# Sparse attention on one core: sums of the 32 best, of rows and of squares on ScalarE, four buffers for scores and best

## The edit

The three steps of the sum and the two of the moments leave VectorE, all but the reciprocal. ScalarE adds up the 32 best in one pass with a running sum, GpSimd adds 1e-10 (`bound`, in front of the product `select`). ScalarE also adds up each row of the residual, GpSimd makes the negative mean of it, and ScalarE sums the squares of the row less its mean; GpSimd works out variance, root and shift from that, in one small step more than before. Scores and best have four buffers, so that the copy of a tile's scores waits for the product three tiles back, not two. The last tiles' sums move into the start of the feed-forward in the same way.

```diff
-        scores = sb("scores", [P, 3, SEQ])
+        scores = sb("scores", [P, 4, SEQ])
         keptT = sb("keptT", [P, NC, P])
-        best = sb("best32", [P, 2, TOPK])
+        best = sb("best32", [P, 4, TOPK])
...
                 def search(t, r):
                     if r == 0:
                         dve.wait_ge(scores_in, t + 1)
+                        if t >= 4:
+                            dve.wait_ge(summed, t * 2 - 7)
                     else:
...
+                def share_of(t):
+                    dve.wait_ge(summed, t * 2 + 2)
+                    if t >= 2:
+                        dve.wait_ge(out_free, t - 1)
+                    nc.vector.reciprocal(share[:, t % 2:t % 2 + 1], total[:, t % 2:t % 2 + 1]).then_inc(shared, 1)
...
-                    if t in (0, 2):
-
-                        moments(NT - 2 + t // 2, 0)
-                        moments(NT - 2 + t // 2, 1)
...
                 def slot(t):
                     for r in range(2):
                         search(t, r)
-                        if r == 0 and t >= 2:
-                            total_of(t - 2, 2)
                         if t >= 1:
                             search(t - 1, r + 2)
-                        if r == 1 and t >= 3:
-                            moments(t - 3, 1)
+                        if r == 1 and t >= 2:
+                            share_of(t - 2)
                         remove(t, r)
                         if t >= 1:
-                            if r == 1:
-                                total_of(t - 1, 0)
                             remove(t - 1, r + 2)
-                            if r == 1:
-                                total_of(t - 1, 1)
-                        if r == 0 and t >= 3:
-                            moments(t - 3, 0)
...
                     search(last, 2)
...
-                    moments(last - 2, 0)
...
-                    moments(last - 2, 1)
+                    share_of(last - 1)
                     round_x(0, 4)
-                    total_of(last, 0)
                     remove(last, 3)
-                    round_x(0, 5)
-                    round_x(0, 6)
-                    total_of(last, 1)
...
-                        if part == 0:
-                            total_of(last, 2)
+                    share_of(last)
...
+                def centre_attended(t):
+                    pool.wait_ge(rows_summed, t + 1)
+                    pool.wait_ge(attended, t)
+                    nc.gpsimd.tensor_tensor(off_mean[:, :], row_sum[:, :], minus_part[:, :], ALU.mult).then_inc(centred, 1)
+
                 def spread_attended(t):
-                    pool.wait_ge(mv_done, t + 1)
-                    pool.wait_ge(attended, t)
-                    nc.gpsimd.tensor_tensor(vare3[:, :], mv3[:, 1:2], eps[:, :], ALU.add).then_inc(ln3_step, 1)
-                    nc.gpsimd.tensor_tensor(shift3[:, :], mv3[:, 0:1], minus_one[:, :], ALU.mult).then_inc(ln3_step, 1)
+                    pool.wait_ge(squared, t + 1)
+                    pool.wait_ge(centred, t + 1)
+                    nc.gpsimd.tensor_tensor(vare3[:, :], square_sum[:, :], part_of[:, :], ALU.mult).then_inc(ln3_step, 1)
+                    pool.wait_ge(ln3_step, t * 3 + 1)
+                    nc.gpsimd.tensor_tensor(vare3[:, :], vare3[:, :], eps[:, :], ALU.add).then_inc(ln3_step, 1)
                     pool.wait_ge(ln3_step, t * 3 + 2)
                     nc.gpsimd.tensor_tensor(rstd3[:, :], vare3[:, :], g.neg_half[:, 0:1],
                                             ALU.pow).then_inc(ln3_step, 1)
                     pool.wait_ge(ln3_step, t * 3 + 3)
-                    nc.gpsimd.tensor_tensor(shift3[:, :], shift3[:, :], rstd3[:, :], ALU.mult).then_inc(shift3_done, 1)
+                    nc.gpsimd.tensor_tensor(shift3[:, :], off_mean[:, :], rstd3[:, :], ALU.mult).then_inc(shift3_done, 1)
+
+                def bound(t):
+                    pool.wait_ge(summed, t * 2 + 1)
+                    mine = total[:, t % 2:t % 2 + 1]
+                    nc.gpsimd.tensor_tensor(mine, mine, small[:, :], ALU.add).then_inc(summed, 1)
 
...
                         residual(t - 3)
+                    bound(t - 2)
                     select(t - 2)
                     if t >= 3:
+                        centre_attended(t - 3)
                         spread_attended(t - 3)
+                bound(NT - 1)
                 select(NT - 1)
                 residual(NT - 2)
+                centre_attended(NT - 2)
                 spread_attended(NT - 2)
...
                     if t == 2:
+                        centre_attended(NT - 1)
                         spread_attended(NT - 1)
...
-                    if t >= 3:
-                        act.wait_ge(selected, t - 2)
-                    nc.scalar.copy(scores[:, t % 3, :], score_ps[t % 2][:, :]).then_inc(scores_in, 1)
+                    if t >= 4:
+                        act.wait_ge(selected, t - 3)
+                    nc.scalar.copy(scores[:, t % 4, :], score_ps[t % 2][:, :]).then_inc(scores_in, 1)
...
+                def total_of(t):
+                    act.wait_ge(found[t % 2], t // 2 * ROUNDS + ROUNDS)
+                    act.wait_ge(summed, t * 2)
+                    if t >= 2:
+                        act.wait_ge(shared, t - 1)
+                    nc.scalar.activation(best_copy[:, :], best[:, t % 4, :], ACT.Identity,
+                                         accum_out=total[:, t % 2:t % 2 + 1]).then_inc(summed, 1)
+
+                def add_up(t):
+                    act.wait_ge(added, t + 1)
+                    if t:
+                        act.wait_ge(centred, t)
+                        act.wait_ge(squared, t)
+                    nc.scalar.activation(squares3[:, :], pre3[:, :], ACT.Identity,
+                                         accum_out=row_sum[:, :]).then_inc(rows_summed, 1)
+
+                def add_squares(t):
+                    act.wait_ge(centred, t + 1)
+                    act.wait_ge(rows_summed, t + 1)
+                    if t:
+                        act.wait_ge(ln3_step, t * 3)
+                    nc.scalar.activation(squares3[:, :], pre3[:, :], ACT.Square, bias=off_mean[:, :],
+                                         accum_out=square_sum[:, :]).then_inc(squared, 1)
...
                 def slot(t):
                     if t >= 2:
+                        total_of(t - 2)
                         mark(t - 2)
                     if t + 1 < NT:
                         keep_scores(t + 1)
+                    if t >= 3:
+                        add_up(t - 3)
                     if t >= 2:
                         turn(t - 2)
                     if t >= 3:
+                        add_squares(t - 3)
                         normalise_attended(t - 3)
                     if t >= 2:
                         weighed_share(t - 2)
...
+                    total_of(NT - 2)
                     mark(NT - 2)
+                    add_up(NT - 3)
                     size_x(0)
                     turn(NT - 2)
+                    total_of(NT - 1)
                     mark(NT - 1)
+                    add_squares(NT - 3)
                     normalise_attended(NT - 3)
                     size_x(1)
                     weighed_share(NT - 2)
                     keep_x(0, 0)
+                    add_up(NT - 2)
...
+                        add_squares(NT - 2)
...
                         weighed_share(NT - 1)
+                    if t == 2:
+                        add_up(NT - 1)
                     if t == 3:
+                        add_squares(NT - 1)
```

More of the change, by code:

```diff
@@ L1845, in stage_attention_and_ffn @@
         left = sb("scores_left", [P, 3, SEQ])
-        scores = sb("scores", [P, 3, SEQ])
+        scores = sb("scores", [P, 4, SEQ])
         keptT = sb("keptT", [P, NC, P])
-        best = sb("best32", [P, 2, TOPK])
+        best = sb("best32", [P, 4, TOPK])
         total, share = sb("total", [P, 2]), sb("share1", [P, 2])
         weighed, pre3 = sb("weighed", [P, DM]), sb("pre3", [P, DM])
-        stats3, mv3 = sb("stats3", [P, 6]), sb("mv3", [P, 2])
+        squares3, row_sum, off_mean, square_sum = sb("squares3", [P, DM]), sb("row_sum", [P, 1]), sb("off_mean", [P, 1]), sb("square_sum", [P, 1])
+        best_copy = sb("best_copy", [P, TOPK])
         vare3, rstd3, shift3 = sb("vare3", [P, 1]), sb("rstd3", [P, 1]), sb("shift3", [P, 1])
-        minus_one, eps = sb("minus_one", [P, 1]), sb("eps3", [P, 1])
+        minus_one, eps, small = sb("minus_one", [P, 1]), sb("eps3", [P, 1]), sb("small3", [P, 1])
+        minus_part, part_of = sb("minus_part", [P, 1]), sb("part_of", [P, 1])
         with ExitStack() as banks:
@@ L1881, in stage_attention_and_ffn @@
         summed, shared, added = sem("summed3"), sem("shared3"), sem("added3")
-        stats_done, mv_done = sem("stats_done3"), sem("mv_done3")
+        rows_summed, centred, squared = sem("rows_summed"), sem("centred3"), sem("squared3")
```

(33 more changed lines are left out.)

## The computation

```python
scores = jnp.einsum('bqe,bke->bqk', q, k)
topk_vals, topk_idx = jax.lax.top_k(scores, TOP_K)          # TOP_K = 32
sparse_scores = jnp.zeros_like(scores).at[b_idx, s_idx, topk_idx].set(topk_vals)
denom = sparse_scores.sum(axis=-1, keepdims=True) + 1e-10
attn = sparse_scores / denom
out = jnp.einsum('bqk,bke->bqe', attn, v)
x = _layernorm(x + out)        # (x - mean) / sqrt(var + 1e-5)
```

## Baseline

| | |
|---|---|
| median of 3 runs | 1959.07 us (1955.89 to 1960.31) |
| the profiled execution, its time | 1955.96 us |
| its span | 1954.1 us |
| sparse attention at its steady pace | from about 1345 to 1648 us of the span |
| busy, whole span | PE 90%, PEld 75%, DVE 71%, POOL 58%, ACT 42% |
| DVE, start of one tile's first MAX8 to that of the next (1438.91 to 1448.80) | 9.89 us |
| ACT, one pass over 128x32 (another stage, eight of them) | 229 ns |
| feed-forward on PE, from one tile's gate product to the next (1733.75 to 1742.35) | 8.6 us |

### Profiler output for the unedited kernel

One profiled execution on the slowest core, in us unless ns is written; L12 is line 12 of the kernel. 1 busy time (PEld: TensorE's weight loads), 2 busy tenths in 40 slices (PEclk: granted clock), 3 DMA queues, 4 the chain that ended last, 5 costly groups with the idle time before them and its releaser, 6 DMA issues. The chain is left out here.

```text
span 1954.1 us, 31437 instructions
## 1 busy us (share of the span) xinstructions
PE 1752.3 (90%) x11034; PEld 1471.1 (75%) x11034; DVE 1379.9 (71%) x2909; ACT 822.7 (42%) x1372; POOL 1128.3 (58%) x883
## 2 busy tenths in 40 slices
PE   5999999999549999999999999498888886999997
PEld 3788777887449999999999999385555555666665
DVE  4676677766626666666667633576999999888884
ACT  4332333322136666666666511263444443344332
POOL 2444435644558889889889711111444444788886
PEclk9999999999769999999999999699999998999999
DMA  2001101110175665665665695320000000000000
GB/s 92 12 23 44 34 22 34 44 34 30 53 230 203 204 205 196 201 216 192 201 218 199 203 359 201 119 76 1 1 1 1 1 1 1 1 11 23 12 22 22
DMA packets 54014, 182.72 MB, mean 94 GB/s; under 512 B 7606, under 2 KB 27702, under 8 KB 38550
## 3 DMA queue, kind: packets, MB, share of 16 engines
q1 hardware_dynamic: 47430, 163.58, 24.9%
q0 software_dynamic: 6480, 17.83, 2.5%
HBM read 158.04 MB, written 23.35 MB: 93 GB/s over the span
## 5 line engine op out<-in xcount | busy, mean ns | idle before, releaser
L1530 POOL TENSOR_TENSOR up_lo<-up_raw,up_hi 128x1024 fp32r<-128x1024 f32 x124 | 293.3, 2394 | 9.4 <-ACT up_hi L1337 9.4
L1469 DVE SCALAR_TENSOR_TENSOR silu<-tanh,gate_ps 128x512 f32<-128x512 f32 x124 | 85.3, 688 | 135.4 <-ACT tanh L1383 135.4
L1247 PE MATMUL up_ps<-x_hi,up_hi 128*128 128x256 f32 x496 | 146.3, 295 | 8.8 <-DVE h_lo L1422 6.4
L1337 ACT CAST up_hi<-up_raw 128x1024 fp32r<-128x1024 f32 x124 | 131.2, 1060 | 35.1 <-DMA up_raw<-in_gupT 35.1
L1247 PE MATMUL gate_ps<-x_hi,up_hi 128*128 128x256 f32 x496 | 139.5, 281 | 6.7 <-issue 6.7
L1537 POOL TENSOR_TENSOR down_lo<-down_raw,down_hi 128x2048 fp32r<-128x2048 f32 x31 | 143.3, 4623 | 0.8
L1265 PE MATMUL y_ps<-down_hi,h_hi 128*128 128x256 f32 x496 | 142.3, 287 | 0.0
L1249 PE MATMUL up_ps<-x_lo,up_hi 128*128 128x256 f32 x496 | 140.8, 284 | 0.0
L1249 PE MATMUL gate_ps<-x_lo,up_hi 128*128 128x256 f32 x496 | 140.3, 283 | 0.0
L1250 PE MATMUL up_ps<-x_hi,up_lo 128*128 128x256 f32 x496 | 139.9, 282 | 0.0
L1267 PE MATMUL y_ps<-down_lo,h_hi 128*128 128x256 f32 x496 | 139.9, 282 | 0.0
(11 more groups left out here) (368 smaller groups left out, 5305.3 us busy)
## 6 DMA issues: line engine op xcount, KB each, us to landing
up_raw<-in_gupT SPq DMA_DIRECT2D x68, 1024.0 KB, 5.4
down_raw<-in_downT SPq DMA_DIRECT2D x34, 1024.0 KB, 4.8
y_back<-by_token SPq DMA_DIRECT2D x8, 1024.0 KB, 5.4
xs<-dispatch SPq DMA_DIRECT2D x31, 260.0 KB, 2.8
up_one<-in_gupT SPq DMA_DIRECT2D x6, 1024.0 KB, 6.7
up_two<-in_gupT SPq DMA_DIRECT2D x6, 1024.0 KB, 7.1
xT<-in_xT SPq DMA_DIRECT2D x8, 512.0 KB, 3.6
xin<-in_x SPq DMA_DIRECT2D x8, 512.0 KB, 3.7
```

Of the source, the lines that this page charges most:

```text
L1247: nc.tensor.matmul(out, up_hi[:, m, cols], x_hi[:, d, :], start=(d == 0), stop=False)
L1337: nc.scalar.copy(up_hi[:, n * G:(n + 1) * G, :], up_raw[:, n * G * PIECE:(n + 1) * G * PIECE].rearrange("p (m n) -> p m n", m=G)).then_inc ...
L1530: nc.gpsimd.tensor_tensor(up_lo[:, tiles, :], up_raw[:, n * G * PIECE:(n + 1) * G * PIECE].rearrange("p (m n) -> p m n", m=G), up_hi[:, ti ...
```

## Expected

VectorE, at 9.89 us a tile, was taken to bound the sparse attention. 17.4 us gained, less some 2 for the second loop and up to 1 at the feed-forward: 1959 less about 15, 1944 us, 8 in 10 between 1938 and 1955.

## Timing with the edit

About level: a run takes 0.28% less time than it did.

| | before | after |
|---|---|---|
| median | 1958.36 us (1955.76 to 1961.31, 15 runs) | 1952.81 us (1950.75 to 1955.94, 15 runs) |
| ratio to before, 95% interval | | 0.9972 (0.9964 to 0.9980) |
| span of the profiled execution | 1954.1 us | 1950.3 us |
| DVE busy in the span | 1379.9 us | 1362.9 us |
| ACT busy in the span | 822.7 us | 858.7 us |

What follows compares the result with a forecast made beforehand.

Steps and rivals of the forecast that it cites:

- The forecast's own terms (17.4 less 2 less 1): Sparse attention: 17.4 us off VectorE over 30 tiles, some 2 us lost to the second loop, up to 1 at the feed-forward.
- VectorE bounds the stretch before and loses 0.58 us of its 9.89 a tile: Steady stretch of the sparse attention: VectorE, busy 50 of 50 us, sheds small steps of 0.58 us, leaving 9.31 a tile.
- The second loop (mask, product, turning, weighing, share, next mask): Sparse attention: loop at 9.41 us behind VectorE, plus about 0.2 for the sum, less about 0.4, so about 9.2, or 9.5.
- give back 0.4 us: Second loop: the fourth buffer lets the scores' copy run during the product, not after it, saving about 0.4 us.
- The gain counts for 30 tiles from 9.89 us each: Steady stretch: VectorE's 0.58 us a tile, from 9.89 to 9.31, counted over 30 tiles as 17.4 us.
- The start of the feed-forward loses up to 1 us: Feed-forward's start: waits a little longer for the last tile's squares on GpSimd, up to 1 us.
- The strongest way to the other side: Second loop: dear running sums on ScalarE or a norm behind the weighing exceed 9.89 us by 0.2 a tile; about 1965 us.

## Review

### Why the prediction had the direction right and the size wrong

The kernel became 5.5 us faster (1958.4 to 1952.8 us, ratio 0.9972, interval 0.9964 to 0.9980), where 15 us were forecast. **The main cause: the change moved the limit of the sparse attention from VectorE to a ring of ScalarE, GpSimd and TensorE (mask, product, turning, weighing, share, sum, next mask), which goes round in 9.37 us a tile, and in 9.72 in the twelve tiles that also turn a weight, so that of 9.89 us a tile only 0.52 and 0.17 were gained; and the new sum of the 32 best itself stands in this ring.** Three measurements show it. With the sum moved out of the ring, to where ScalarE waits for TensorE anyway, the ring took 9.15 and 9.51 us and the kernel 1946.7 us, 6.1 less than the change. With another pass of the same size put into the ring the kernel took 1959.7 us, and the gain was gone. The same extra pass in the kernel before, where VectorE's 9.89 us set the pace, left that kernel at 1958.9 us, beside 1959.1 without it.

The ring is not all of the shortfall. The forecast's own terms (17.4 less 2 less 1) come to 14.4 us, and the two profiled executions differ by 3.8, so 10.6 us are missing between them: 5.4 in tiles 1 to 28, of which the ring's longer pace makes 3.7, 2.9 in the last three tiles, where the ring set the pace before and after, 1.0 ahead of tile 1 and 1.3 at the end of the span.

The steps one by one:

- *VectorE bounds the stretch before and loses 0.58 us of its 9.89 a tile.* Right in the main: it came to 9.34 us where 9.31 were expected. It is busy for 50 of 50 us after the change too, but its part of the chain that ended last fell from 13% to 1% of the span. It ran some 6 us ahead of the ring; then its reciprocal, which needs the sum out of the ring, held it at the ring's 9.37 us a tile, and at the handover to the feed-forward it waited 11.5 us.
- *The second loop (mask, product, turning, weighing, share, next mask) comes to about 9.2 us, and 9.5 with a weight, so VectorE remains the limit in the tiles without one.* This is the step that failed, by the size of a term. It was right that the sum costs the loop 0.2 us (0.21 measured from its start to the start of the mask). But letting the scores' copy run early, by the fourth buffer, was to give back 0.4 us, a figure that none of the forecast's rows shows, and it gave 0.26: from the start of the product to the first weighing product it took 4.10 us before and 3.84 after. The copies of the turned tile now wait for TensorE itself, which delivers the first half 0.70 us after it begins to turn (1566.97 to 1567.67 us). So the loop was 0.17 to 0.22 us longer than expected, in every tile, which put it above VectorE's 9.34 in all of them, by 0.03 us without a weight and by 0.38 with one.
- *The gain counts for 30 tiles from 9.89 us each.* Also too much. The product of the kernel before started every 9.84 us in the mean from tile 1 to tile 28, since its first tiles ran at the loop's 9.41, and the last three tiles waited for the loop before and after. Tiles 1 to 28 gained 8.26 us in the profiled executions (265.60 to 257.34).
- *The start of the feed-forward loses up to 1 us.* It did, 0.95 us: TensorE waited 1.06 us for ScalarE, which stood before the last tile's squares and norm; the kernel before has no such wait.
- *Not foreseen: the last tiles of the ring.* With no more scores to make, TensorE idles 4.2 us ahead of each turning there, the granted clock was 0.66 to 0.83 in stretches of 10 us, and sixteen weighing products took up to 5.56 us against 3.69. The kernel before had the same (up to 4.92 us); from tile 28 to tile 30 the change lost 1.2 us, and that, like the 1.3 us at the end of the span, was not tried apart and stays open.

The part of the change that the forecast rightly leaned on was the fourth buffer. With three buffers again, and all the rest of the change, the kernel took 1972.9 us, 14 more than before: the scores' copy and the pass over the residual's rows then stand ahead of the copies of the turned tile, and the ring takes 10.01 us a tile.

The strongest way to the other side was that running sums far dearer than a plain pass, or a norm that ends behind the weighing, push the loop over 9.89 us. Neither happened in the change: the sum cost 0.21 us, and behind the norm the share still waited 0.82 us for TensorE. A loop that becomes longer than VectorE's pace was the right thing to fear; it went over 9.89 us only with three buffers.

The Trainium skill says in "ScalarE activation tables: per-element evaluation and per-set limits", section "What a function is on this engine", that the accumulator output adds the results along the free dimension into the engine's accumulator. The trace agrees: each running sum shows as the pass and, behind it, a read of the accumulator (ACTIVATION_READ_ACCUMULATOR, 128x1) of 0.19 to 0.20 us. Pass and read overlap, and for 128x32 they held ScalarE for 0.21 to 0.22 us from start to start (1572.50 to 1572.72 us).

### What to carry to other kernels

Before work is moved off a full engine, work out the next ring of waits round the other engines: what each in-order engine does between two of its own starts, with the moved work in it. The gain per tile is the old pace less the longer of the relieved engine and that ring, and a small pass belongs where its new engine waits anyway: the same 0.21 us a tile cost 6 to 7 us where it made the limiting ring longer, and nothing that could be measured in the kernel before, whose ring had time to spare. A full engine need not be the limit: VectorE was busy for 50 of 50 us, and its part of the chain that ended last was 1% of the span.

### What the runs showed of the hardware

At the end of the attention TensorE's granted clock fell after it had idled. Two stretches of the changed kernel (us, then busy us of PE, PEld, DVE, ACT, POOL, the granted clock, the DMA share and GB/s):

```profile
1600.00:1620.00 20.00, 16.63 (x65) 10.49 (x64) 20.00 (x28) 11.43 (x28) 9.48 (x17) 1.00 0.00 0
1620.00:1630.00 10.00, 6.82 (x22) 5.69 (x23) 9.97 (x14) 4.27 (x9) 4.01 (x8) 0.66 0.00 0
```

With 16.6 of 20 us busy the clock stood at full, 2.4 GHz. Then TensorE idled for 4.25 us (1618.93 to 1623.18). Read by single microseconds, the clock was 1.00 up to 1622, 0.50 to 0.51, which is 1.2 GHz, from 1622 to 1628, and 1.00 again from 1629. The Trainium skill, in "TensorE: Matmul & The Clock Gate", section Part 1: The HAM clock gate (the "warmup" mystery), says that the clock is at half in its idle state and that activity releases it; the trace agrees in this stretch. So in these last tiles, where TensorE has no more scores to make between the products, the ring pays a second time: sixteen weighing products of it took 5.56 us instead of 3.69.

The clock also fell without such an idle time. In the kernel before, sixteen weighing products in the middle of the stretch (1562.92 us) took 5.38 us, at 0.83 from 1560 to 1570 us, behind idle times of 1.09 and 0.58 us; the next product of mask and scores came 11.10 us after the last, and the loop made up for it at 9.41 us a tile while VectorE kept its 9.89. With three buffers of scores the same happened twice, behind idle times of 0.81 to 0.98 us, and there was no such reserve to take it up. Through the steady stretch of the changed kernel with four buffers the clock stood at full (1.00 from 1400 to 1620 us). What makes it fall in one tile and not in the next, no run here shows.
